# A fused retention and three-block FFN kernel: first loads by token tiles, integer weights and scales on ScalarE's ring behind tiles 3 and 4, biases on three partitions, and a half-output wait between pairs

### What is the reference?

```python
# B, S, D = 8, 512, 256; 16 heads of 16; GROUP = 16; 6 layers of 256x256; rank 32
def retention(Q, K, V):                  # q, k rotated and scaled by position tables
    scores = einsum('bhsd,bhtd->bhst', xpos(Q), xpos(K)) * decay_mask
    return einsum('bhst,bhtd->bhsd', scores, V)
x = x + tanh(g_xattn[0]) * retention(layernorm(x), ctx, ctx)
h = layernorm(x)
for blk in range(3):
    for i in (2 * blk, 2 * blk + 1):
        w = (q[i] / 7.5 - 1) * repeat(scale[i], GROUP, axis=1)
        y = inp @ w.T + bias[i] + (inp @ la[i].T) @ lb[i].T
        inp = gelu(layernorm(y) * gamma[blk] + beta[blk]) if i == 2 * blk else None
    h = y + h
x = x + tanh(g_ffn[0]) * h
```

### What was edited?

First loads: x, ctx and the tables come in halves of two token tiles in the order of their use. The load of the integer weights and the two scale loads move from SyncE's queue to ScalarE's, behind its evacuations of units 3 and 4, and the low-rank matrices go behind ScalarE's first clearing. The biases are read onto three partitions (one for each block) instead of 65, split there into three bf16 parts, and nine DMAs carry the parts to `bias_rows`. VectorE clears the second half of `v_pair`. Conversion of the odd layers, the bias parts, `add_lora`, `scale_w2` and `w2_less_high` stand elsewhere in the order. Between pairs, TensorE's first state update waits for three of the four output halves instead of four, and the scores of the next pair's unit 1 go ahead of it. The core of the diff:

```diff
 sync:
-            load_x(0, 0); load_tables(0, 0); load_ctx(0, 0); load_tables(0, 1)
-            load_tables(1, 0); load_tables(1, 1)
+            for half in range(2):
+                load_first(x, x_v, half, x_in[0] if half else x_first)
+                load_tables(half, 0)
+                load_first(ctx, ctx_v, half, ctx_in[0] if half else ctx_first)
+                load_tables(half, 1)
             load_x(0, 1)
             load_ctx(0, 1)
-            sp.dma_start(q_int[:, :, :], q_d).then_inc(q_in, 16)
             sp.wait_ge(two_zero, 1)
-            spread_half(0, 0, 0)
-            for k in range(NF):
-                sp.dma_start(w_scale[:, k, :], scale_d[...].broadcast_to(...)).then_inc(scale_in[k], 16)
-            spread_half(0, 0, 1)
-            spread_queries(0, 1)
+            spread_queries(0, 0)
+            spread_half(0, 1, 0)
+            sp.wait_ge(rows_zero, 1)
+            sp.wait_ge(bias_rounded, BIAS_PARTS)
+            for j in range(BIAS_PARTS):
+                for b in range(BLOCKS):
+                    sp.dma_start(bias_rows[PAIR_W * j:PAIR_W * j + 1, b], bias_parts[b:b + 1, j]).then_inc(bias_set, 16)
+            spread_half(0, 1, 1)
 gpsimd, ahead of the pairs:
+            for j in range(BIAS_PARTS - 1):
+                bias_less_row(j)               # on 3 partitions x 256
             gate_rows(0, 0); gate_rows(0, 1)
             for k in range(NF): pool.wait_ge(scale_in[k], 16)
             for b in range(BLOCKS): scale_weight(2 * b, w1_scaled)
-            for b in range(BLOCKS - 1):
-                bias_less_row(b)               # on 65 partitions x 768
-                scale_w2(b)
 gpsimd, in pair(0):
                 for d in range(2):
                     inverse_std(p, ln_event(0, 0, d))
+                    if p == 0:
+                        scale_w2(d)
                 if p == 0:
                     scale_w2(BLOCKS - 1)
-                    for b in range(BLOCKS - 1):
-                        w2_less_high(b)
                 inverse_std(p, ln_event(0, 1, 0))
-                if more:
-                    prepare_k(p + 1, 0, 0 if p == 0 else 1)
+                if p == 0:
+                    w2_less_high(0)
+                elif more:
+                    prepare_k(p + 1, 0, 1)
                 inverse_std(p, ln_event(0, 1, 1))
+                if p == 0:
+                    w2_less_high(1)
...
-                    for t in range(1 if p == 0 else 2, 3):
+                    for t in range(0 if p == 0 else 2, 3):
                         prepare_k(p + 1, 0, t)
 scalar:
-            act.dma_start(bias_f, bias_d.partition_broadcast(BIAS_ROWS)).then_inc(bias_in, 16)
+            act.dma_start(bias_f, bias_d).then_inc(bias_in, 16)
             for u in range(UNITS):
                 evacuate_qk(0, u, bank[6 + u % 2])
+                if u == 3:
+                    act.dma_start(q_int[:, :, :], q_d).then_inc(q_in, 16)
+                if u == 4:
+                    for k in range(NF):
+                        act.dma_start(w_scale[:, k, :], scale_d[...].broadcast_to(...)).then_inc(scale_in[k], 16)
-                if u in (2, T + 1):
-                    evacuate_lora(u // T)
-                if u in (T, UNITS - 2):
-                    for l in (0, 2, 4) if u == T else (1, 3, 5):
-                        dequantise(l)
+                if u == 3: evacuate_lora(range(2))
+                if u == 4: evacuate_lora(range(2, LAYERS))
+            for l in (0, 2, 4):
+                dequantise(l)
 scalar, beside unit u of pair(0):
-                if u in (2, 4): bias_part(u // 2)
-                if u in (3, 5): centre_w1((u - 3) // 2)
-                if u in (4, 5, 6): split_w2(u - 4)
+                if 2 <= u < 2 + BLOCKS: dequantise(2 * u - 3)
+                if u >= UNITS - 2:
+                    centre_w1(u - UNITS + 2)
+                    split_w2(u - UNITS + 2)
 vector, in pair(0):
-                    if p == 0 and 1 <= u < UNITS - 1:
-                        add_lora((u - 1) // NF, (u - 1) % NF)
+                    if p == 0 and u >= UNITS // 2:
+                        add_lora((u - UNITS // 2) // NF, u % NF)   # block 2: behind the first FFN step
 tensor, first state update of a pair:
-                    pe.wait_ge(t_ev, 3 * UNITS * (p + 1))
+                    pe.wait_ge(t_ev, 3 * UNITS * (p + 1) if p else 3 * (UNITS - 1))
                     if p >= 1:
-                        pe.wait_ge(o_ev, 2 * SLOTS * p)
+                        pe.wait_ge(o_ev, 2 * SLOTS * p - 1)
 tensor, end of a pair:
                     scores(p + 1, 0)
                 h_to_tokens(p, 1)
+                if more:
+                    scores(p + 1, 1)
 tensor, prologue (transposes of unit u):
+                if u == UNITS - 2:
+                    scores(0, 0)               # was behind unit 7
```

More of the change, by code:

```diff
@@ L32 @@
 QUERY_TILES = 4
-BIAS_ROWS = 65
+BIAS_PARTS = 3
 LN_EPS = 1e-5
@@ L96, in build @@
         u_exact = sb("u_exact", [P, NF, S])
-        bias_h = u_exact[0:BIAS_ROWS].rearrange("p f n -> p (f n)")[:, 0:BLOCKS * D // 2].bitcast(BF16).rearrange(
-            "p (b d) -> p b d", b=BLOCKS)
         outT = u_exact[:, 1].rearrange("p (b f n) -> p b f n", b=2, f=NF)
@@ L113, in build @@
         w1_minus_mean = sb("w1_minus_mean", [P, BLOCKS, NF])
-        bias_st = sb("bias_st", [P, BLOCKS, 6])
-        bias_mv = sb("bias_mv", [P, BLOCKS, 2])
+        bias_st = sb("bias_st", [P, 6])
+        bias_mv = sb("bias_mv", [P, 2])
         rs = sb("rs", [P, SLOTS, 2, 2])
@@ L127, in build @@
         q_int = sb("q_int", [P, LAYERS * NF, D], I32)
-        bias_f = zn[0:BIAS_ROWS, 1, 0:BLOCKS, :]
+        bias_f = zn[0:BLOCKS, 0, 0, :]
+        bias_parts = zn[0:BLOCKS, 0, 2:4, :].rearrange("p t d -> p (t d)").bitcast(BF16).rearrange("p (j d) -> p j d", d=D)
         w_scale = shared[:, 0:NF * LAYERS * D].rearrange("p (k o) -> p k o", k=NF)
@@ L133, in lora_sum @@
         def lora_sum(l):
-            return lora_first[:, l] if l < 4 else qr[:, NF * (l - 4):NF * (l - 3), :].rearrange("p a d -> p (a d)")
+            if l < 4:
+                return lora_first[:, l]
+            return u_exact[:, 0] if l == 4 else zn[:, 1, 2:4, :].rearrange("p t d -> p (t d)")
         bank = [es.enter_context(nc.psum_tensor(f"bank{i}", [P, 512], F32)) for i in range(8)]
@@ L145, in build @@
         zn_moved = sem("zn_moved")
-        v_zero, v_ready, two_zero, ones_set, half_set = sem("v_zero"), sem("v_ready"), sem("two_zero"), sem("ones_set"), sem("half_set")
+        v_zero, v_two_zero, v_ready, two_zero, ones_set, half_set = sem("v_zero"), sem("v_two_zero"), sem("v_ready"), sem("two_zero"), sem("ones_set"), sem("half_set")
         gate_tanh = sem("gate_tanh")
@@ L149, in build @@
         w1_mean, w1_centred = sem("w1_mean"), sem("w1_centred")
-        bias_rounded, bias_rest, bias_set = sem("bias_rounded"), sem("bias_rest"), sem("bias_set")
+        bias_rounded, bias_rest, rows_zero, bias_set = sem("bias_rounded"), sem("bias_rest"), sem("rows_zero"), sem("bias_set")
+        x_first, ctx_first = sem("x_first"), sem("ctx_first")
         w_deq, w1_scaled, w2_scaled = sem("w_deq"), sem("w1_scaled"), sem("w2_scaled")
@@ L224, in load_tables, with load_first @@
                 sp.dma_start(tab[:, tiles, sides], tab_d[:, tiles, sides]).then_inc(tab_in[half][side], 16)
[L226 to L231, removed]
+            def load_first(dst, src, half, done):
+                tiles = slice(T // 2 * half, T // 2 * (half + 1))
+                sp.dma_start(dst[:, 0, tiles], src[0][:, tiles]).then_inc(done, 16)
+            for half in range(2):
[3 more added lines that the diff above has]
+                load_tables(half, 1)
             load_x(0, 1)
             load_ctx(0, 1)
-            sp.dma_start(q_int[:, :, :], q_d).then_inc(q_in, 16)
             sp.wait_ge(two_zero, 1)
-            spread_half(0, 0, 0)
-            groups = P // GROUP
-            for k in range(NF):
-                sp.dma_start(w_scale[:, k, :],
-                             scale_d[k * groups:(k + 1) * groups].unsqueeze(1).broadcast_to([groups, GROUP, LAYERS * D])
-                             ).then_inc(scale_in[k], 16)
-            spread_half(0, 0, 1)
-            spread_queries(0, 1)
+            spread_queries(0, 0)
[6 more added lines that the diff above has]
+            spread_half(0, 1, 1)
             for p in range(PAIRS - 1):
@@ L362, in bias_less_row @@
             def bias_less_row(j):
-                pool.wait_ge(bias_set, j + 2)
-                pool.tensor_tensor(bias_f, bias_f, bias_h[:, :, :], ALU.subtract).then_inc(bias_rest, 1)
+                pool.wait_ge(bias_rounded, j + 1)
+                pool.tensor_tensor(bias_f, bias_f, bias_parts[:, j], ALU.add).then_inc(bias_rest, 1)
+            pool.memset(eps[:, :], LN_EPS).then_inc(eps_set, 1)
             pool.memset(minus_half[:, :], -0.5).then_inc(half_set, 1)
             pool.memset(ones[:, :], 1.0).then_inc(ones_set, 1)
```

(111 more changed lines are left out.)

### What did one profiled run look like?

The page is one execution under the profiler, slowest core; times in us unless marked ns, Lnnn a source line. Parts: engine busy times, 40 slices in busy tenths (PEclk is TensorE's granted clock), DMA queues, the critical chain, the costliest instruction groups (busy, mean ns, idle before and its releaser), DMA issues.

```text
span 370.6 us, 9353 instructions
## 1 busy us (share of the span) xinstructions
PE 336.6 (91%) x3784; PEld 273.3 (74%) x3784; DVE 247.9 (67%) x665; ACT 225.3 (61%) x456; POOL 191.3 (52%) x292
## 2 busy tenths in 40 slices
PE   0776889999999899999999899999999999999994
PEld 0565777778778788778877688778877788878772
DVE  5695497656575786756666676756666786565664
ACT  3896257767768623667868423667868524664560
POOL 4220958897869014787778013787778012412210
PEclk9999899999999999999999999999999999999999
DMA  7976003300000503300101403300101400000003
GB/s 232 381 204 155 20 2 117 115 0 23 21 16 15 157 4 118 113 2 19 38 2 28 145 5 115 115 0 14 41 5 29 144 4 4 0 3 0 0 2 113
DMA packets 20073, 23.36 MB, mean 63 GB/s; under 512 B 1853, under 2 KB 18365, under 8 KB 19902
## 3 DMA queue, kind: packets, MB, share of 16 engines
q1 hardware_dynamic: 19296, 22.03, 19.6%
q10 hardware_dynamic: 734, 0.74, 0.8%
HBM read 14.37 MB, written 4.19 MB: 50 GB/s over the span
## 4 chain that ended last, share of the span: by engine, by line
PE 67%; DVE 13%; DMA 6%; ACT 6%; POOL 3%; issue 2%; SPq 1%; DVEq 0%; ACTq 0%; POOLq 0%
PE bank L992 9%; PE bank L848 9%; PE bank L953 8%; PE bank L961 8%; PE bank L906 5%; PE bank L998 5%; PE bank L887 5%; PE bank L869 4%; PE bank L979 4%; DMA q_two<-qT 3%; DVE st L633 3%; DMA tab<-in_tables 3%; PE bank L916 3%; PE bank L952 2%; DVE u_lo L690 2%
## 5 line engine op out<-in xcount | busy, mean ns | idle before, releaser
L296 POOL TENSOR_TENSOR ve<-mv,eps 128x2 f32<-128x2 f32 x64 | 12.8, 200 | 113.0 <-DVE mv L639 112.6
L633 DVE BATCH_NORM_STATS2 st<-bank 128x6 f32<-128x256 f32 x96 | 36.4, 421 | 42.1 <-PE bank L961 42.1
L408 ACT ACTIVATE zn<-bank,rs 128x256 f32<-128x256 f32 x96 | 40.6, 478 | 31.8 <-POOL rs L298 31.5
L953 PE MATMUL bank<-w,h 128*128 128x256 f32 x192 | 56.5, 380 | 0.0
L961 PE MATMUL bank<-w,h 128*128 128x256 f32 x192 | 54.5, 379 | 0.0
L662 DVE TENSOR_TENSOR sT<-bank,const 128x512 f32<-128x512 f32 x64 | 43.2, 685 | 14.3 <-PE bank L848 14.0
L417 ACT ACTIVATE u_exact<-bank 128x256 f32<-128x256 f32 x32 | 12.3, 384 | 60.3 <-PE bank L906 60.3
L298 POOL TENSOR_TENSOR rs<-ve,minus_half 128x2 f32<-128x2 f32 x64 | 45.0, 704 | 5.0
L439 ACT ACTIVATE u_hi<-bank,vec 128x512 fp32r<-128x512 f32 x48 | 35.0, 789 | 13.2 <-PE bank L979 13.2
L992 PE MATMUL bank<-u_hi,w_hi 128*128 128x512 f32 x96 | 41.8, 435 | 0.5 <-ACT u_hi L439 0.5
L697 DVE SCALAR_TENSOR_TENSOR h<-bank,vec,h 128x512 f32<-128x512 f32 x48 | 33.7, 745 | 11.1 <-PE bank L998 10.8
(11 more groups left out here) (87 smaller groups left out, 676.3 us busy)
## 6 DMA issues: line engine op xcount, KB each, us to landing
x<-in_x SPq DMA_DIRECT2D x8, 512.0 KB, 3.6
ctx<-in_ctx SPq DMA_DIRECT2D x8, 512.0 KB, 4.8
q_two<-qT SPq DMA_DIRECT2D x64, 64.0 KB, 2.0
out<-zn SPq DMA_DIRECT2D x8, 512.0 KB, 3.8
tab<-in_tables SPq DMA_DIRECT2D x4, 512.0 KB, 10.5
q_int<-in_qweights SPq DMA_DIRECT2D x1, 1536.0 KB, 15.0
shared<-in_scales SPq DMA_DIRECT2D x2, 768.0 KB
zn<-in_bias ACTq DMA_DIRECT2D x1, 195.0 KB
```

Of the source, the lines that this page charges most:

```text
L408: act.activation(zn[:, s, 2 * d + i, :], bank[2 * s + d][:, i * D:(i + 1) * D], ACT.Identity, scale=rs[:, s, d, i:i + 1]).then_inc(zn_read ...
L633: dve.bn_stats(st[:, s, d, i, :], src(s, d, i)).then_inc(ln_st, 1)
L953: pe.matmul(out, hT[s][:, 0, t * P:(t + 1) * P], w1[:, blk, 0, :], start=False, stop=False, skip_group_check=True)
```

### What were the times without the change?

| | us |
|---|---|
| three runs | 377.96, 373.85, 371.37 (median 373.85) |
| the profiled execution, its own time | 372.48 |
| its span | 370.6 |
| mean granted TensorE clock | 0.994 of full |
| TensorE busy (share of the span) | 336.6 (91%) |
| VectorE busy | 247.9 (67%) |
| ScalarE busy | 225.3 (61%) |
| GpSimd busy | 191.3 (52%) |

### What did the forecast say?

The prediction took GpSimd's chain from the scale loads to the first FFN product as binding: 373.85 less 7 (earlier first product) less 3 (crossings) plus 0.5 (extra key product), about 364.5 us, range 359.5 to 370.

### What happened to the run time?

The kernel now needs 1.2% more time.

| | before | after |
|---|---|---|
| median | 373.52 us (4 runs) | 376.68 us (4 runs, 375.56 to 378.86) |
| the profiled execution, its own time | 372.48 | 378.86 |
| its span | 370.6 | 377.0 |
| mean granted TensorE clock | 0.994 | 0.975 |
| first FFN product of pairs 0, 1, 2, 3 | 63.88, 148.26, 231.78, 314.08 | 60.98, 154.72, 238.35, 320.52 |

The ratio is 1.012 (95% interval 1.006 to 1.018): slower by about 1%, where 2.5% faster was forecast. The profiled execution is the slowest of the four: it stands 6.4 us above the profiled one of before, where the medians differ by 3.2 us. The row of first products says where.

What follows compares the result with a forecast made beforehand.

Steps and rivals of the forecast that it cites:

- an earlier first FFN product: Prologue, pair 0: the first FFN product comes at about 57 us in place of 63.88, 7 us earlier.
- the three crossings between pairs: Between pairs: each loses 1.4 us to the last output half; the shorter wait should save about 1 us, 3 in all.
- 0.5 us of cost: First FFN: GpSimd has one key product (2 us) more, of which perhaps 0.5 us shows.
- the chain that was named: Prologue: scales in at about 40 us, GpSimd releases slot 0's normalisation at about 50 instead of 56.96; said to bind.
- such issues: ScalarE pays 4 us for issuing the moved DMAs and gets it back by less clearing and conversion.
- the wait for that half: Prologue: the scores' 2.48 us wait for the second query half, formerly queued behind the scales, should go with its own queue.
- The strongest way to the other side: Prologue: scales land only at 50 us, sharing engines with integers and spreads; GpSimd's chain moves later, kernel about 376 us.

### Why was the prediction wrong?

The prediction summed 7 us for an earlier first FFN product, 3 us for the three crossings between pairs, and 0.5 us of cost, and gave 364.5 us. The kernel took 376.68 us, slower than before by 1.2% (0.6 to 1.8%).

**The main cause: what was moved out of the prologue and the first retention landed in front of work on in-order engines, in pair 0's first FFN.** From the first product of pair 0 to that of pair 1 the changed kernel took 93.74 us where the kernel before took 84.38. The forecast allowed 0.5 us there, for one more key product on GpSimd, and passed over the move of ScalarE's rounding of the last second-layer weight to the end of the second FFN step. GpSimd takes that weight's remainder at a fixed place in its program; it stood 4.50 us in front of it, did three products of the next pair behind it, and came 3.1 us late to a layer-norm step that TensorE then waited 3.2 us for, at half clock behind it. With that rounding alone moved forward to the first FFN step, the stretch fell by 5.66 us; with it moved alone to the end of the second step in the kernel before, the stretch grew by 5.67 us. (The whole times spread more: that last kernel was only 0.5% slower than before, 0.0 to 1.0%, less than its trace says, and the first of the two 1.2% faster than before, which is more. That part is open.) The Trainium skill, "PSUM — Partial Sum Buffer", section "Engine vs sequencer instructions", says that the queues of ScalarE, VectorE and GpSimdE are strict FIFO. The trace agrees: the three products behind the wait took 6.0 us, ran without a wait of their own once it had ended, and none passed the waiting instruction.

**A second step of the same kind was missed.** ScalarE's centring and rounding of block 1's first and second weights came to stand ahead of slot 1's normalisation, and waited for VectorE's low-rank sum, itself moved from units 1 to 6 to units 4 to 7. TensorE waited 2.5 us, so the 2.9 us that the first product had gained were spent 5 us later. With these weights behind the normalisation alone, that wait was gone and the stretch fell by 1.81 us. With both moves, and VectorE's low-rank sum of block 2 behind the next statistics, it took 85.56 us and the kernel 369.36 us, 1.9% below the one before (1.3 to 2.6%); the 1.2 us that this stretch still has above the 84.38 of before stay unexplained.

**The earlier start: 2.9 to 6 us for 7, and not set by the chain that was named.** The forecast said that the chain from the scale load through GpSimd binds the first product: scales in at about 40 us, normalisation released at about 50, product at 57. GpSimd began to scale at 42.30 us, the release ended at 53.73 and the product came at 60.98 in one profile; in another it was 41.80, 51.54 and 57.92. In neither did that chain bind. TensorE ran from the scores that had waited for the queries' second half up to the first product with no wait over 0.22 us, as these lines show (timeline of TensorE in the changed kernel, 34 to 66 us; L947 transposes the normalised tiles):

```profile
33.76 2.08 PE L873 MATMUL bank<-q_two,k_head 64*128 64x128 f32 x16 [1.83 <-DMA q_two<-qT]
...
56.36 0.66 PE L947 MATMUL bank<-const,zn 128*128 128x128 f32 x4
...
60.98 0.27 PE L975 MATMUL bank<-bias_rows,ones 128*128 128x256 bf16 x1
```

The normalised tiles were ready 1.0 us ahead of these transposes in this profile and 0.6 us in the other, so GpSimd's chain lay close behind. With the loads issued behind unit 5 it began at 45.30, TensorE waited 3.0 us for the tiles, and the product came at 62.50: only there does the chain bind. ScalarE's three issues of the integers and the scales took 1.7 us; the forecast had put 4 us on such issues.

What set the start was TensorE's own work behind the queries' second half, and its clock. The forecast said that the wait for that half "should go" with a queue of its own: it was 2.48 us before, and 1.83 us after in one profile and 0.60 in the other. From 24 to 42 us the DMA engines moved 2.76 MB, at 153 GB/s, the loads of the integers and the scales together with the queries, and the copies of 64 KB took up to 12.7 us to land. The Trainium skill, "DMA: Bandwidth & Descriptors", section "Issuing engines are not separate DMA queues", says that DMAs started by different engines run on the same 16 DMA engines and interleave. The trace is in line with it: the shortest of these copies landed in 2.0 us. No run took the loads away, so that what the wait owes to them is not shown. Behind the wait of 1.83 us TensorE ran from 34 to 42 us at 0.50 of its clock, where the kernel before had about 3.4 us of half clock. The work from these scores up to those of two units later took 11.12 us there (33.76 to 44.88) and 7.06 us in the other profile (34.48 to 41.54), and these 4.1 us are more than the difference between 60.98 and 57.92. The half clock was no term of the sum at all.

**The crossings gave about 0.15 us each and not 1.** The forecast took the wait of 1.4 us for the last output half as time to be saved. From pair 2's first product to pair 3's, at full clock in both kernels, it is 82.30 us before and 82.17 after. (From pair 1's to pair 2's it is 83.52 before and 83.63 after, but the first has an idle time of 0.97 us in the retention that the trace explains by no wait, and the second has about 3.4 us of half clock behind the crossing; in the second profile of the changed kernel, without that half clock, it is 82.19.) The wait has changed its name. TensorE at the first crossing, before and then after (timelines from 118 and from 124 us):

```profile
122.30 0.45 PE L869 MATMUL bank<-ctx,kr 64*64 64x64 f32 x8 [1.38 <-DVE zn L703]
122.68 1.16 PE L848 MATMUL bank<-q_two,k_head 64*128 64x128 f32 x16
123.77 0.45 PE L869 MATMUL bank<-ctx,kr 64*64 64x64 f32 x8
```

```profile
127.48 1.16 PE L873 MATMUL bank<-q_two,k_head 64*128 64x128 f32 x16
128.57 0.45 PE L894 MATMUL bank<-ctx,kr 64*64 64x64 f32 x8
130.23 0.45 PE L894 MATMUL bank<-ctx,kr 64*64 64x64 f32 x8 [1.21 <-DVE state L695]
```

Before, the scores of unit 1 filled the time between the first two state updates, in which VectorE evacuates the state. Now they fill the time ahead of the first update, and the second one waits 1.21 us for VectorE. From the start of the output transposes (119.83 and 126.46) to the second update it is 3.94 us before and 3.77 after. This was read from the traces; the crossing was not changed in a run of its own.

**The strongest way to the other side** was given as scales that land at 50 us. They did not; the loss came from a part of the diff that the sum did not hold.

### What carries over to other kernels?

When work is moved out of a crowded stretch, find for each moved piece the instruction that waits for it on the other engines, and what stands behind that instruction in program order: a consumer left at its old place turns the move into a stall of everything behind it. Here the place of one rounding of 0.66 us, at the end of the second FFN step instead of in the first, cost 5.7 us in the stretch of pair 0. A chain that lies close behind another is not the one to forecast from: the start followed TensorE's own work and its clock, and the GpSimd chain only where the scales came 3.5 us later. And a wait is only saved where nothing takes its place: if the fill comes from between two dependent steps, the second step waits instead.

### What did the runs show of the hardware?

A wait of 1.83 us in the prologue, with TensorE otherwise busy for 5.93 of the 6 us before it, was followed by about 10 us at half clock (1.2 GHz) although TensorE was busy throughout. A wait of 1.21 us at the second crossing between pairs was followed by 4 us with a mean of 0.57 in one profile of the changed kernel and by none in the other; a wait of 2.51 us behind the first FFN product was followed by half clock in the second profile and not in the first. Waits of one to a few microseconds in a nearly full TensorE can thus cost more than their length, by an amount that differs from run to run.

The granted clock did not show every slow stretch. In the kernel with all three moves the eight transposes of a unit's queries took 2.08 us at 19.75 and at 24.20 us, where the changed kernel took 1.16 us for eight such (at 18.08 and 20.46), and the granted clock is shown as 1.00 for both. That is the profile with the latest start of the kernels that issue the loads behind units 3 and 4 (62.41).
